# One-hots of five tables in padded rows, transposes emptied by one engine, and a new layout of SBUF in a recommendation tower

**Profiler page.** How to read it: one execution, slowest core, us unless ns; L and a number is a source line. 1 busy time by engine, 2 the same in 40 slices (tenths; PEclk the granted TensorE clock), 3 DMA queues, 4 the chain that set the end, 5 groups by cost and what they waited for, 6 DMA issues and landing times.

```text
span 396.1 us, 10137 instructions
## 1 busy us (share of the span) xinstructions
PE 334.3 (84%) x4266; PEld 325.4 (82%) x4266; DVE 216.0 (55%) x375; ACT 109.7 (28%) x215; POOL 279.2 (70%) x263
## 2 busy tenths in 40 slices
PE   3386669997999959999999989998999799987556
PEld 2386558996999959999999879997999799986556
DVE  2789649834576335745576336834574348633212
ACT  4541532222313212123313321223212331141211
POOL 5888778777787777777787778777877778772000
PEclk9599889999999989999999989999999999999858
DMA  8974353442244232442344233332343233312120
GB/s 219 259 179 124 109 179 103 91 120 66 81 106 118 64 96 73 91 123 56 97 106 128 57 90 90 81 122 81 86 91 122 55 91 95 68 52 64 38 35 1
DMA packets 42052, 38.65 MB, mean 98 GB/s; under 512 B 31189, under 2 KB 33365, under 8 KB 42007
## 3 DMA queue, kind: packets, MB, share of 16 engines
q1 hardware_dynamic: 32361, 20.88, 19.4%
q0 software_dynamic: 8192, 16.79, 16.7%
q10 hardware_dynamic: 1453, 0.34, 0.4%
HBM read 32.39 MB, written 5.59 MB: 96 GB/s over the span
## 4 chain that ended last, share of the span: by engine, by line
POOL 70%; issue 20%; PE 5%; DMA 2%; ACTq 2%; DVE 0%; POOLq 0%; ACT 0%
POOL arrived L369 70%; PE ps L451 3%; ACTq L281 1%; PE ps L444 1%; DMA ids_all<-in_ids_dram 1%; DMA arrived<-in_tbl_dram,ids_all 1%; DMA z_scratch<-prod 1%; PE ps_tr L429 1%; PE ps L506 1%; ACTq L273 0%; POOLq L117 0%; DVE prod L245 0%; DVE h L673 0%; DVE pairs_t L586 0%; ACT pairs_t L705 0%
## 5 line engine op out<-in xcount | busy, mean ns | idle before, releaser
L369 POOL DMA_INDIRECT arrived<-in_tbl_dram,ids_all x256 | 278.4, 1087 | 79.8 <-issue 77.7
L411 PE MATMUL ps<-onehot,table 125*128 125x256 f32 x1280 | 158.4, 286 | 12.9 <-DVE table L579 8.8
L411 PEld LDWEIGHTS ps<-onehot,table 125*128 125x128 f32 x1280 | 156.4, 194 | 13.9 <-DVE table L579 13.5
L568 DVE TENSOR_SCALAR onehot<-ids_wide,vocab_f 125x768 fp32r<-125x768 f16 (+1 forms) x192 | 129.6, 675 | 27.7 <-PE ps L411 12.8
L238 DVE COPY cols<-ps_tr 128x384 f32<-128x384 f32 (+1 forms) x40 | 24.5, 613 | 66.4 <-PE ps_tr L429 66.2
L444 PE MATMUL ps<-cols 128*52 128x52 f32 x2048 | 55.1, 214 | 5.7 <-issue 4.4
L444 PEld LDWEIGHTS ps<-cols 128*52 128x52 f32 x2048 | 52.4, 129 | 8.8 <-issue 5.9
L429 PE MATMUL ps_tr<-ident,arrived 128*128 128x128 f32 x272 | 40.9, 288 | 21.4 <-DMA arrived<-in_tbl_dram,ids_all 17.0
L429 PEld LDWEIGHTS ps_tr<-ident,arrived 128*128 128x128 f32 x272 | 32.4, 147 | 23.6 <-DMA arrived<-in_tbl_dram,ids_all 17.9
L451 PE MATMUL ps<-pairs_t,w 120*128 120x256 f32 (+1 forms) x288 | 42.1, 296 | 9.4 <-DVE pairs_t L586 9.4
L695 ACT COPY cols<-ps 128x1024 f32<-128x1024 f32 (+3 forms) x32 | 23.7, 768 | 92.9 <-PE ps L411 92.9
(11 more groups left out here) (44 smaller groups left out, 94.5 us busy)
## 6 DMA issues: line engine op xcount, KB each, us to landing
z_scratch<-prod SPq DMA_DIRECT2D x62, 84.5 KB
ids_wide<-ids_scratch SPq DMA_DIRECT2D x7, 640.0 KB
arrived<-in_tbl_dram,ids_all POOLq DMA_INDIRECT x256
raw_a<-in_tbl_dram SPq DMA_DIRECT2D x4, 448.0 KB
arrived<-in_r_dense_features_dram SPq DMA_DIRECT2D x16, 64.0 KB, 2.6
raw_b<-in_tbl_dram SPq DMA_DIRECT2D x2, 448.0 KB
raw_d<-in_tbl_dram SPq DMA_DIRECT2D x2, 448.0 KB
arrived<-in_tbl_dram SPq DMA_DIRECT2D x2, 448.0 KB
```

The source lines that it names most:

```text
L369: pool.indirect_dma_start(arrived[:, T % RING, a, :], None, tables[f], bass.IndirectOffsetOnAxis(ids_all[:, T, f:f + 1], 0)).then_inc(s_ro ...
L411: last = nc.tensor.matmul(group_half(k, x), table[0:VP, FIRST_OF[k] + x, part, q * D:(q + 1) * D], onehot[0:VP, e % OH, x, :], start=(q == ...
L568: nc.vector.tensor_scalar(onehot[0:VP, e % OH, 0:count, :], ids_wide[0:VP, FIRST_OF[k]:FIRST_OF[k] + count, :], vocab_f[0:VP, q:q + 1], No ...
```

**Starting point.**

- median of 3 runs: 398.42 us (398.05 to 399.69)
- the profiled execution, and its span: 397.92 us, 396.1 us
- TensorE matmul busy: 334.3 us (84%)
- VectorE busy: 216.0 us (55%)
- ScalarE busy: 109.7 us (28%)
- GpSimd busy: 279.2 us (70%)
- 192 one-hots on VectorE (L568): 129.6 us, 675 ns each; 0.76 us for four tables
- 80 copies of transposes (L238): 24.5 us on VectorE, 22.9 us on ScalarE

**Computes.**

```python
e = jnp.stack([tbl_f[ids[:, f]] for f in range(26)], axis=1)      # 2048 x 26 x 128, tables of 1000 to 125000 rows
combined = jnp.concatenate([dense[:, None, :], e], axis=1)        # 27 slots
interactions = jnp.einsum('bfd,bgd->bfg', combined, combined)
z = jnp.concatenate([dense, interactions[:, TRIU_I, TRIU_J]], axis=1)   # 128 + 351
h = jnp.concatenate([z, dense], axis=1)                           # 607
h = jnp.maximum(h @ W_top1 + b_top1, 0.0)                         # 512
h = jnp.maximum(h @ W_top2 + b_top2, 0.0)                         # 256
y = h @ W_top3                                                    # 2048 x 1
```

**Patch.** The picked tables form two groups of five instead of three groups of four, three and three, so that a phase has 16 one-hots instead of 24, each of five tables. A row of a one-hot in SBUF is 258 elements apart from the next instead of 256. The wait of a one-hot for the one before is gone. ScalarE empties all ten batches of transposes of a phase; VectorE emptied half of them. Ten buffers hold the raw tables, where there were eight, two of them in the third place of the ring of arriving rows. The pairs share their SBUF with the products, and the second layer's output shares that of the split pairs. Some orders are changed, as shown.

```diff
-PICKED = [[(9, 4, 4)], [(1, 7, 3)], [(2, 9, 2), (23, 1, 1)]]
+PICKED = [[(1, 7, 3), (2, 9, 2)], [(9, 4, 4), (23, 1, 1)]]
...
+ROW = NS + 2
-RAWS = 8
+RAWS = 10
+GROUP_BANKS = 3
...
+        with nc.sbuf_tensor("raw_c", [P, RAWS - 4, VQ * D], F32) as raw_c:
+            pass
-        onehot = sb("onehot", [P, OH, WIDE, NS], F32R)
+        onehot = sb("onehot", [P, OH, WIDE, ROW], F32R)
...
-            copy(dst, src).then_inc(s_cols[me], 1)
+            copy(dst, src).then_inc(s_cols, 1)
...  # empty_products
             if T > 0:
                 engine.wait_ge(s_z, 64 * T)
+            else:
+                engine.wait_ge(s_ids_d, 32)
+            if T > 0 and T % TP == 0:
+                engine.wait_ge(s_pairs_lo, 3 * (T // TP))
...  # GpSimd, and the same in load_dense
-                if T == RING - 1:
-                    pool.wait_ge(s_lo, RAWS)
...  # pick
-                if n == 0:
-                    pe.wait_ge(s_lo, FIRST_OF[k] + len(IN_GROUP[k]))
-                elif k == 0:
+                if n > 0 and k == 0:
...
-                else:
-                    for q in (2 * k - 2, 2 * k - 1):
+                if n > 0:
+                    for q in ((0,), (1, 2, 3))[k]:
                         pe.wait_ge(s_prod[q % 2 == 0], quarters_done(TP * n - 1, q))
...
+                        if n == 0 and q == 0:
+                            pe.wait_ge(s_lo, FIRST_OF[k] + x + 1)
...
-                                                    onehot[0:VP, e % OH, x, :],
+                                                    onehot[0:VP, e % OH, x, 0:NS],
...  # turn
-                    e = V if i % 2 else S
-                    pe.wait_ge(s_cols[e], batches_done(e, i))
+                    pe.wait_ge(s_cols, i - 1)
...  # TensorE, each phase
-                pick(n, 2)
...
-                    first_layer(n - 1, range(2, 4))
+                    first_layer(n - 1, range(2, 3))
                 turn(T0, 4)
+                if n > 0:
+                    first_layer(n - 1, range(3, 4))
...  # one_hot
-                    if e > 0:
-                        dve.wait_ge(s_onehot, e)
-                    nc.vector.tensor_scalar(onehot[0:VP, e % OH, 0:count, :],
+                    nc.vector.tensor_scalar(onehot[0:VP, e % OH, 0:count, 0:NS],
...  # VectorE, each phase
                 if n == 0:
-                    split_piece(4)
                     split_piece(5)
                     split_piece(6)
-                one_hot(n, 1, range(VQ))
-                if n == 0:
+                    one_hot(0, 1, range(0, 1))
                     split_piece(7)
                     split_piece(8)
                     split_piece(9)
-                one_hot(n, 2, range(VQ))
+                one_hot(n, 1, range(n == 0, 6))
+                if n > 0:
+                    low_pairs(n - 1, range(2))
+                one_hot(n, 1, range(6, VQ))
                 if n == 0:
                     split_piece(10)
                     split_piece(11)
-                empty_batch(dve, copy, V, T0, 1)
-                if n > 0:
-                    low_pairs(n - 1)
-                empty_batch(dve, copy, V, T0, 3)
-                if n > 0:
-                    for m in range(M1):
-                        low_h1(n - 1, m)
-                empty_products(dve, copy, V, T0, 1)
+                else:
+                    low_pairs(n - 1, range(2, 3))
                 if n + 1 < PHASES:
                     one_hot(n + 1, 0, range(0, 1))
-                empty_products(dve, copy, V, T0, 3)
-                empty_batch(dve, copy, V, T1, 0)
+                if n > 0:
+                    low_h1(n - 1, 0)
+                    low_h1(n - 1, 1)
                 if n + 1 < PHASES:
                     one_hot(n + 1, 0, range(1, 2))
-                empty_batch(dve, copy, V, T1, 2)
+                if n > 0:
+                    low_h1(n - 1, 2)
+                    low_h1(n - 1, 3)
+                empty_products(dve, copy, V, T0, 1)
+                empty_products(dve, copy, V, T0, 3)
                 if n + 1 < PHASES:
-                    one_hot(n + 1, 0, range(2, 3))
-                empty_batch(dve, copy, V, T1, 4)
+                    one_hot(n + 1, 0, range(2, OH))
...  # ScalarE, each phase
+                    for i in range(5, NX):
+                        split_piece(i)
+                    act.wait_ge(s_lo, NX)
                 empty_picks(n, 0)
...
-                empty_picks(n, 2)
-                empty_batch(act, copy, S, T0, 0)
-                empty_batch(act, copy, S, T0, 2)
+                empty_picks(n, 1)
+                empty_batch(act, copy, T0, 0)
+                empty_batch(act, copy, T0, 1)
                 if n > 0:
                     high_h1(n - 1, 0)
                     high_h1(n - 1, 1)
-                empty_batch(act, copy, S, T0, 4)
+                empty_batch(act, copy, T0, 2)
+                empty_batch(act, copy, T0, 3)
+                empty_batch(act, copy, T0, 4)
...
                 empty_products(act, copy, S, T0, 2)
-                empty_batch(act, copy, S, T1, 1)
-                empty_batch(act, copy, S, T1, 3)
+                empty_batch(act, copy, T1, 0)
+                empty_batch(act, copy, T1, 1)
+                empty_batch(act, copy, T1, 2)
+                empty_batch(act, copy, T1, 3)
+                empty_batch(act, copy, T1, 4)
```

More of the change, by code:

```diff
@@ L76, in users_before @@
     return [j for j in range(i) if raw_of(j) == raw_of(i)]
-def batches_done(e, count):
-    return count // 2 if e == V else (count + 1) // 2
+GROUP_BANKS = 3
 FIRST_LAYER_BANK, H2_BANK, Y_BANK, PRODUCT_BANK = 0, 0, 1, 2
@@ L139, in dlrm_tower @@
         h1 = sb("h1", [P, 2, M1, NS], F32R)
+        w1 = sb("w1", [P, 2, 4, M1, P], F32R)
+        w2 = sb("w2", [P, 2, M1, M2, P], F32R)
         with nc.sbuf_tensor("ids_t", [P, 2, P], F16) as ids_t:
             pass
[L142 to L145, removed]
+        with nc.sbuf_tensor("pairs_f", [P, 3, NS], F32) as pairs_f:
             pass
         prod = sb("prod", [P, 2, COLS, GT], F32)
-        pairs_f = sb("pairs_f", [P, 3, NS], F32)
         with nc.sbuf_tensor("raw_a", [P, 2, VQ * D], F32) as raw_a:
+            pass
+        with nc.sbuf_tensor("ahead", [P, 2, NS], F32), nc.sbuf_tensor("h2", [P, M2, NS], F32) as h2:
             pass
@@ L187, in dlrm_tower @@
         s_tr = sem("s_tr")
-        s_cols = [sem("s_cols_v"), sem("s_cols_s")]
+        s_cols = sem("s_cols")
         s_prod_ps = sem("s_prod_ps")
@@ L210, in raw @@
             j = raw_of(i)
-            if j < 6:
-                return (raw_a, raw_b, raw_d)[j // 2][:, j % 2, :]
-            return arrived[:, RING - 1, VQ * (j - 6):VQ * (j - 5), :].rearrange("p a d -> p (a d)")
+            return raw_a[:, j] if j < 2 else raw_d[:, j - 2] if j < 4 else raw_c[:, j - 4]
         def raw_loads(i):
-            return sum(2 if j in (NX, NX + 1) or j < NX else 1 for j in users_before(i) + [i]) + (i == NX + 1)
+            return sum(3 if j == NX + 1 else 2 if j <= NX else 1 for j in users_before(i) + [i])
         def pieces(i):
@@ L230, in pieces, with empty_batch @@
                      w1[0:rows, HI, k], w1[0:rows, LO, k]) for a, (k, rows) in enumerate(blocks)]
-        def empty_batch(engine, copy, me, T, b):
+        def empty_batch(engine, copy, T, b):
             i = T * NB + b
@@ L251, in group_half @@
         def group_half(k, x):
-            return ps[:, 2 * k + x // 2, NS * (x % 2):NS * (x % 2) + NS]
+            return ps[:, GROUP_BANKS * k + x // 2, NS * (x % 2):NS * (x % 2) + NS]
         def h1_half(n, m):
@@ L295, in load_dense @@
             def load_dense(T):
-                if T == RING - 1:
-                    sp.wait_ge(s_lo, RAWS)
                 if T >= RING:
@@ L434, in multiply @@
                 if q == 0:
-                    for e in (V, S):
-                        pe.wait_ge(s_cols[e], batches_done(e, NB * (T + 1)))
+                    pe.wait_ge(s_cols, NB * (T + 1))
                     if T % TP == 0:
@@ L580, in split_piece, with low_pairs @@
                 last.then_inc(s_lo, 1)
-            def low_pairs(n):
-                for k in range(3):
+            def low_pairs(n, ks):
+                for k in ks:
                     rows = slice(0, CHUNK_ROWS[k])
@@ L620, in _ @@
             split_piece(3)
+            split_piece(4)
             for n in range(PHASES):
@@ L664, in _ @@
                     empty_results(n - 1)
-                if n + 1 < PHASES:
-                    one_hot(n + 1, 0, range(3, OH))
                 empty_products(dve, copy, V, T1, 3)
                 low_dense(n)
-            low_pairs(PHASES - 1)
+            low_pairs(PHASES - 1, range(3))
             for m in range(M1):
@@ L693, in empty_picks @@
                     dst = cols[:, :, :, s0:s0 + (count - 1) * step + 1:step, :].rearrange("d t g x p -> d x (t g) p")
-                    src = ps[:, 2 * k:2 * k + 2, :].rearrange("d b (h g p) -> d (b h) g p", h=2, p=2)[:, x:x + count]
```

(11 more changed lines are left out.)

**Forecast.** GpSimd's gathers and TensorE were taken to pace the kernel before, TensorE alone the changed one. Minus 17.0, 5 and 3.5, plus 10.5 and about 2, gave minus 13 us: 385 us, between 378 and 394.

**Outcome.** New time over old: 0.965, so faster.

The changed kernel takes 385.06 us (384.33 to 385.63, 4 runs), the kernel before 399.06 us (398.05 to 399.72, 4 runs). The ratio is 0.965, with a 95% interval of 0.9619 to 0.9681. The profiled execution took 384.84 us, with a span of 382.9 us.

The account below looks back on a forecast made before the run.

Parts of the forecast that it names:

- waits for rows: TensorE's seven waits for gathered rows, 17.0 us in all, were to go: minus 17.0 us.
- GpSimd and TensorE pace the kernel almost together: Kernel before: GpSimd's gathers take 44.7 us a phase, phases lie 45.0 us apart, TensorE late only by its waits.
- The sum over TensorE's waits: Whole kernel: minus 17.0 for rows, 5 for pairs, 3.5 for batch four, plus 10.5 and about 2: minus 13 us.
- The padding frees the gathers: GpSimd beside padded one-hots of five tables: gathers no longer disturbed, 32 x 1.25 = 40 us a phase.
- One-hots at 1.46 us: VectorE's padded one-hots of five tables, at the split subtractions' pace: about 1.46 us for 1280 elements.
- The selection 1.5 us longer: TensorE's selecting matmuls in each phase: the last ten end near 21.0 us instead of 19.45, costing 1.5 us.
- The wait for pairs: TensorE's waits for the pairs' low halves, 9.4 us in eight: mostly hidden by the longer selection, minus 5 us.
- the gap of 0.63 us ahead of the products: Transposes of batch four, moved before the first layer's last quarter: about 0.5 us more hidden, minus 3.5 us in all.
- The first phase: VectorE has splits and one-hots to do at once in the first phase: plus about 2 us.
- less 10.5 for one-hots: Cost of the slower pace of one-hots in the selections, 1.5 us a phase: plus 10.5 us.
- ScalarE "has room": ScalarE takes over all the transposes' copies and has room; no term in the sum.
- The strongest way to a slower kernel: One-hots of 1.65 us: 2.3 us more in seven phases, some 3 in the first, ending near 404 us.

**Why the prediction was right, and where it was off.**

The forecast was 385 us in a range of 378 to 394, and 385.06 us was measured. The main cause is the one forecast: padded rows of five tables make VectorE's one-hots slower (892 to 1537 ns) and stop them from stretching GpSimd's gathers (1198 to 978 ns on average), and the gathers had paced the kernel. Without the padding the changed kernel takes 427.8 us.

- **The gathers set the pace before.** With two of sixteen gathers a tile replaced by plain DMAs and all else kept, the kernel before took 379.2 us instead of 398.9, and TensorE's waits for rows went from 17.0 us to none. In the changed kernel a gather takes 978 ns on average instead of 1087, and the waits are gone as well.
- **It was one engine, not two.** The forecast had GpSimd and TensorE pace the kernel almost together, with phases 45.0 us apart. That was the length of one phase; six in a row average 262.43 / 6 = 43.7 us, and they are GpSimd's: 204.22 us for the 192 gathers of six phases is 1.064 us each, and with the 0.30 us between two of them 32 make 43.7 us. GpSimd waited for TensorE nowhere, so TensorE's waits were slack. The sum over TensorE's waits came out because TensorE alone sets the phase of the changed kernel.
- **The padding frees the gathers.** The changed kernel without it took 427.8 us: one-hots of 0.89 us, gathers of 1198 ns, and 51.0 us of waits for rows. This is the run that shows the cause: 43 us hang on two elements of padding. Neither half is a gain by itself: without the padding the groups of five are slower than the kernel before (398.9 us), and the same rows in the kernel before, with its groups of four, three and three tables, took 417.1, because 24 slower one-hots a phase made the selection 4.5 us longer. The Trainium skill, in "SBUF — State Buffer", section "SBUF: two separate sides", has it that while VectorE runs an operation in a two-port mode, GpSimd cannot write the descriptors of its DMAs. The traces agree in the durations: 2.1 us for a gather beside the fast one-hots, 0.94 beside slow ones. Which mode an operation is in they do not show.
- **One-hots at 1.46 us.** Forecast from the pace of the split subtractions; ten in a row took 14.62 us.
- **The selection 1.5 us longer.** It was forecast to end 21.0 us after its start, and ended 21.2 us after it in the steady phases, against 19.45 before. The wait for pairs vanished behind it (9.4 us before, 4.0 after, all at the end; 5 was forecast to go), and so did the gap of 0.63 us ahead of the products in seven phases (4.4 us, forecast at 3.5).
- **The first phase was mis-sized.** About 2 us were forecast as its cost, for VectorE's having splits and one-hots to do at once, and 2.2 of the 17.0 us of waits for rows lay in it and were to go: nearly nothing in all. The second selection began 4.2 us later. Part of it was queue order: two one-hots that waited 7.4 us for the wide ids stood ahead of two copies of products, and the write of the products to DRAM, which the next tile's copies need, began at 62.45 us instead of 56.38. With those one-hots moved behind the copies in the first phase the kernel took 383.7 us, and its third selection began only 0.8 us earlier, because the one-hots themselves then came late.
- **A gain was missing from the sum.** From the second selection to the end the change won 14.2 + 3.2 = 17.4 us; the forecast's terms for that stretch (14.8 for rows, 5 for pairs, 3.5 ahead of the products, less 10.5 for one-hots) make 12.8. In that stretch TensorE's waits fell by 19.9 us (14.8 for rows, 5.4 for pairs, 4.4 ahead of the products, less 4.7 new ones for one-hots), and its busy time rose by only 2.5 us, from 295.7 to 298.2, although the seven selections became 13.3 us longer, waits included. The forecast had no term for the clock, and the clock accounts for about 3 us of TensorE's time: in two of the six phases of before the granted clock averages 0.96, and TensorE is busy 41.4 us instead of 39.85. The changed kernel has one such phase, the first after the start (41.5 us instead of 40.55). About 3 us more of the small rise in busy time are not accounted for.
- **Part of the exactness was luck.** The error in the first phase, 4.4 us, and the one behind it, 4.6 us, have opposite signs, so that the total was closer than its terms.
- **ScalarE "has room" was said too lightly.** It had, but the forecast gave this part no gain. With the copies shared again and placed as well as I found, the kernel took 391.2 us, still less than the kernel before. So relieving VectorE of 24.5 us of copies is worth about 6 us of the gain, or less if a better placing exists.

The strongest way to a slower kernel that was named beforehand was a one-hot of 1.65 us; at 1.46 us back to back it did not come about.

**What to carry to other kernels.**

When GpSimd issues DMAs at the pace that the kernel needs, look at what VectorE runs beside them: a gather of 0.94 us beside operations of 0.89 us took 2.1. Making VectorE's operation slower can then pay, but here only with fewer and wider operations that keep it near its consumer's pace (the padding alone cost 18 us). Work that another engine with room can take over helps on top (about 6 us here). And before a copy is put into an engine's queue, look at what stands ahead of it: one copy behind one wait for a DMA kept TensorE waiting for 7.3 us. Moving it gave back only 2.6, since the next wait was close behind.

**What the runs showed of the hardware that was not expected.**

**The stretch of a gather is no share of the one-hots' time.** In the kernel before, one-hots of 0.75 us for four tables and 0.64 for three went with a mean gather of 1087 ns; in the changed kernel without padding, one-hots of 0.89 us, of less total time (112.7 against 129.6 us), went with 1198. What seems to matter is how operation and gap fit the gather: with 0.89 us and gaps of 0.31, each gather in the stretch looked at lasted through a second one-hot. No run varied the gap alone.

**A wait can cost TensorE more than itself, but not every wait does.** In the phase of the kernel before that began at 195.55 us, TensorE waited 2.13 us for rows, and then ran seven transposes in 1.61 us and nine matmuls in 2.27, where the changed kernel, which did not wait, took 0.98 and 1.32. The window of those transposes in the kernel before, with the granted clock as the third number from the end:

```profile
229.50:233.50 4.00, 3.79 (x19) 3.80 (x20) 1.22 (x2) 0.64 (x1) 2.87 (x4) 0.57 0.51 151
```

The same work in the changed kernel:

```profile
224.50:228.00 3.50, 3.50 (x42) 3.44 (x38) 3.12 (x3) 1.90 (x5) 2.59 (x4) 1.00 0.29 84
```

A mean of 0.57 over 4 us is mostly the lower level of 1.2 GHz. The same happened behind the wait of 4.24 us that ended at 143.59: from 145.5 to 147.5 us the granted clock was 0.50. Behind the other five waits for rows (2.23 us in the first phase, then 2.13, 1.26, 2.14 and 2.90) the seven transposes took 0.98 us each time. The changed kernel had one such fall, to 0.50 from 70 to 72 us, behind a wait of 3.52 us for a copy of ScalarE. The Trainium skill ("TensorE: Matmul & The Clock Gate", section "HAM oscillation — how this bites in real kernels") describes such a fall of the clock where TensorE waits for DMA. The trace agrees for two of the seven waits. Why the wait of 2.13 us at 229.71 was followed by a fall and the one at 98.11, as long, was not, is not shown.
